# The output's residual added by TensorE instead of VectorE in a Mamba + FFN kernel, with all work places laid out anew

## The chip, the cores and the metric

The kernel runs on the 8 cores of one Trainium2 chip. Each core takes 4 of the 32 sequences (rows in the code); nothing is exchanged between cores. The metric is the device time in microseconds of the slowest core. Engines: PE is TensorE, DVE is VectorE, ACT is ScalarE, POOL is GpSimd, SP is SyncE, which issues most DMAs.

## The reference

```python
xn = layernorm(x)                        # x: 32 x 512 x 256, float32
# mamba block on xn (own layernorm, gain, shift)
xh = layernorm(xn) * g + b
xi, z = split(xh @ W_in)                 # 512 channels each
u  = silu(causal_conv4(xi) + conv_b)
dt_lo, B, C = split(u @ W_xp)            # 16, 16, 16
delta = softplus(dt_lo @ W_dt + dt_bias)
h_t = h_(t-1) * exp(delta_t * A) + (delta_t * u_t) * B_t   # 512 x 16 states, 512 time steps
y_t = sum_n h_t[n] * C_t[n] + u_t * D_skip
mamba = (y * silu(z)) @ W_out + xn
ffn = (silu(xn @ Wg.T) * (xn @ Wu.T)) @ Wd.T     # int weights / 127, hidden 768
out = x + mamba + ffn
```

So the output is `(x + xn) + y_gated @ W_out + hg @ W_d`. The term `x + xn` is the residual that the change is about.

## The kernel before, in words

A core works through 4 rows. A row has 4 channel tiles of 128 channels and 8 pairs of states for each tile: 32 steps a row, 128 in all, numbered g. One step is a chain over four engines on a 128 x 1024 tile (2 states x 512 time positions):

- ACT makes the decays `exp(delta * A)` (`decays`, L939, two instructions of 511 columns). It needs the exp table; DT (softplus) and the SILU stages need other tables, so each change of function set is a table load (L749).
- DVE or POOL makes the drive (L1105 on DVE, L1244 on POOL), as `STEP_KINDS` says by letter: `p` POOL into SBUF, `s` DVE into SBUF, `d` DVE into PSUM.
- DVE scans (L1135).
- POOL multiplies by C (`weigh`, L1231). A `j` in `WEIGH_JOINED` joins a step with the next into one instruction of twice the size.
- PE adds the weighted states up in PSUM by transposing products (`add_step`, L723).

`h` is a ring of 8 buffers: the drive or scan of step g waits until PE has summed step g - 8. The decays that go to SBUF have a ring of 4.

Around these steps stand the row's other stages: LN and LN2 (transposes of the normalised rows), XI and Z (the input product), TAP (convolution), XP, DT, DU, GATE, UP, DOWN (the FFN), YGATE, TURN (transposes of the gated y), OUT. There is no run-time scheduler. Four tables (`FIRST_PLAN` to `LAST_PLAN`) give for each stage and each engine a step number relative to its row; the stages of an engine are sorted by it and issued in that order between the steps. Negative numbers are places in the row before (for the first row, ahead of the first step), numbers above 32 in the row after; what lies past step 128 is issued after the last step, in sorted order. `DRIVE_SPOTS` does the same for the drives.

The output is made in two halves, each a bank of PSUM (`general`, only two of them, shared with all other stages). DOWN 0 and 1 fill half 0 with the FFN product, DOWN 2 and 3 half 1. OUT 0 and 1 (PE, L675 to L687) add `y_gated @ W_out` for channel tiles 0 to 2, OUT 2 and 3 for tile 3, and the last of these marks the bank filled. The residual is not kept on the chip: ACT's SUM stage makes `x + xn` in place, SP stores it to `out` (`spill`), reads it back into `RES` (`reload`; the memory of `XHT`) once the next row's XI and Z are done with that memory, and DVE's stage OUT (L1071 to L1077) adds bank and `RES` into `RES`. SP then stores `RES` (`store`). SP is one queue in program order: load of the next x, store, spill, reload, spread of B and C (`BC<-rows_out`).

In the last row OUT 1, TURN 3, OUT 2 and OUT 3 of PE come after step 127, in this order.

## Time and profile before

| what | value |
|---|---|
| time, median of 3 runs | 491.3 us (490.62 to 492.66) |
| the profiled execution | 489.23 us |
| its span on the slowest core (core 3) | 487.4 us |
| spans of the eight cores | 481.0 to 487.4 us |
| busy: PE, DVE, POOL, ACT | 454.7, 454.5, 430.7, 370.9 us |

The span runs from the first to the last instruction of a core. Busy time counts instructions of the engine itself, not waits, branches or the issue of DMAs. PE's busy time is a modelled one, in which instructions overlap. The granted clock is TensorE's, as a share of full speed.

### The profile page before, as it was taken

The numbers are of one execution on the slowest core, as the hardware profiler recorded it, in microseconds if no ns is written. First come the engines' busy times: TensorE is split into PE (matmuls) and PEld (weight loads), VectorE is DVE, ScalarE is ACT, GpSimd is POOL, SyncE is SP. The second block draws the span as 40 slices with busy tenths as digits, with TensorE's granted clock in tenths as the row PEclk, the third lists the DMA queues.
The fourth block names the chain that finished last, engine by engine and source line by source line (L and its number), as shares of the span: only waits on it lengthen the run. The fifth ranks groups of instructions, "written<-read, shape, count | busy, mean of one in ns | idle before, by whom it ended". The sixth has DMA issues, their size and how long they took to land.

```text
span 487.4 us, 6320 instructions; the slowest of 8 cores (481.0 to 487.4 us)
## 1 busy us (share of the span) xinstructions
PE 454.7 (93%) x2184; PEld 327.1 (67%) x2184; DVE 454.5 (93%) x362; ACT 370.9 (76%) x549; POOL 430.7 (88%) x185
## 2 busy tenths in 40 slices
PE   8989988999999998989799999999999898988886
PEld 7436756677568876476468876767657785646774
DVE  4768999899999999999999999999899999999994
ACT  3799999679997689599799679779898665675530
POOL 2307999999899999969899999999989999999991
PEclk9887886888888899999988888888888889899999
DMA  7678101001486511001278510100373902000001
GB/s 216 226 219 311 56 0 44 1 0 45 108 278 207 163 43 45 0 2 43 56 261 274 165 44 1 44 1 0 67 276 112 300 24 67 0 0 1 2 0 44
DMA packets 16800, 45.64 MB, mean 94 GB/s; under 512 B 1264, under 2 KB 11376, under 8 KB 12928
## 3 DMA queue, kind: packets, MB, share of 16 engines
q1 hardware_dynamic: 16480, 44.98, 29.5%
q8 instruction: 17, 0.28, 0.2%
q10 hardware_dynamic: 288, 0.26, 0.2%
q14 instruction: 15, 0.12, 0.1%
HBM read 39.99 MB, written 5.24 MB: 93 GB/s over the span
## 4 chain that ended last, share of the span: by engine, by line
POOL 34%; PE 31%; issue 13%; DVE 11%; ACT 8%; DMA 2%; POOLq 0%; DVEq 0%; ACTq 0%; SPq 0%
POOL h L1231 23%; POOL h L1244 8%; PE general L582 7%; DVE h L1135 7%; PE y_du L723 6%; PE general L589 6%; DVE drive L1105 3%; ACT L749 3%; PE general L611 2%; PE general L622 2%; ACT decay L939 2%; PE general L635 2%; PE y_du L703 2%; DMA BC<-rows_out 2%; ACT decay_p L939 1%
## 5 line engine op out<-in xcount | busy, mean ns | idle before, releaser
L1231 POOL TENSOR_TENSOR h<-h,BC 128x1024 f32<-128x1024 f32 (+1 forms) x110 | 296.0, 2715 | 9.9 <-DVE h L1135 9.5
L723 PEld LDWEIGHTS y_du<-eye,h 128*128 128x128 f32 x1024 | 129.9, 152 | 44.5 <-issue 22.1
L723 PE MATMUL y_du<-eye,h 128*128 128x128 f32 x1024 | 146.1, 296 | 13.8 <-POOL h L1231 11.4
L1135 DVE TENSOR_TENSOR_SCAN h<-decay,drive 128x1024 f32<-128x1024 f32 x66 | 150.2, 2276 | 2.3 <-issue 1.4
L1135 DVE TENSOR_TENSOR_SCAN h<-decay_p,h 128x1024 f32<-128x1024 f32 x60 | 136.4, 2274 | 2.8 <-POOL h L1244 1.4
L939 ACT ACTIVATE decay_p<-DELTA,negA 128x511 f32<-128x511 f32 x120 | 77.8, 681 | 34.1 <-DVE h L1135 33.7
L939 ACT ACTIVATE decay<-DELTA,negA 128x511 f32<-128x511 f32 x136 | 89.7, 711 | 0.7 <-DVE h L1135 0.6
L1105 DVE TENSOR_TENSOR drive<-y_du,BC 128x1024 f32<-128x1024 f32 x66 | 80.5, 1219 | 2.3 <-ACT y_du L889 1.5
L749 ACT ACT_TABLE_LOAD x50 | 64.2, 1283 | 2.5 <-PEq L1312 1.7
L1244 POOL TENSOR_TENSOR h<-YGT,BC 128x1024 f32<-128x1024 f32 x26 | 61.4, 2370 | 0.0
L582 PE MATMUL general<-XNT,W_u 128*128 128x512 f32 x96 | 51.3, 667 | 3.5 <-DVE HG L1038 3.3
L582 PE MATMUL general<-XNT,W_g 128*128 128x512 f32 x96 | 51.3, 672 | 1.0 <-ACT XN L742 1.0
L589 PE MATMUL general<-W_d,HG 128*128 128x256 f32 x192 | 51.0, 422 | 1.1 <-ACT YGT L742 0.9
L1244 POOL TENSOR_TENSOR h<-XC,BC 128x1024 f32<-128x1024 f32 x20 | 47.3, 2369 | 1.9 <-DMA BC<-rows_out 1.1
L589 PEld LDWEIGHTS general<-W_d,HG 128*128 128x128 f32 x192 | 39.8, 213 | 9.7 <-issue 2.6
L622 PE MATMUL general<-W_in,XHT 128*128 128x128 f32 x256 | 35.4, 301 | 0.8 <-DVE CPRE L1022 0.5
L622 PEld LDWEIGHTS general<-W_in,XHT 128*128 128x128 f32 x256 | 33.9, 215 | 3.1 <-issue 3.1
L1022 DVE SCALAR_TENSOR_TENSOR CPRE<-general,vecs,CPRE 128x511 f32<-128x511 f32 (+2 forms) x39 | 28.5, 744 | 6.3 <-ACT CPRE L806 5.4
L582 PEld LDWEIGHTS general<-XNT,W_u 128*128 128x128 f32 x96 | 18.6, 209 | 22.6 <-issue 16.2
L589 PE MATMUL general<-W_out,YGT 128*128 128x256 f32 x128 | 33.3, 412 | 0.3 <-ACT YGT L916 0.3
L582 PEld LDWEIGHTS general<-XNT,W_g 128*128 128x128 f32 x96 | 19.2, 215 | 19.8 <-issue 16.6
L611 PE MATMUL general<-XHT,W_in 128*128 128x512 f32 x56 | 29.3, 662 | 1.7 <-DVE CPRE L1022 1.1
(104 smaller groups left out, 450.4 us busy)
## 6 DMA issues: line engine op xcount, KB each, us to landing
BC<-rows_out SPq DMA_DIRECT2D x30, 1024.0 KB, 7.8
XHT<-out SPq DMA_DIRECT2D x4, 512.0 KB, 3.8
out<-XHT SPq DMA_DIRECT2D x8, 256.0 KB, 2.2
CPRE<-x SPq DMA_DIRECT2D x3, 512.0 KB, 11.1
out<-CPRE SPq DMA_DIRECT2D x3, 512.0 KB, 2.9
W_in<-w_in SPq DMA_DIRECT2D x2, 512.0 KB, 9.3
rows_out<-xp_rows SPq DMA_DIRECT2D x8, 128.0 KB, 3.6
HG<-w_gate SPq DMA_DIRECT2D x1, 768.0 KB, 8.8
```

The lines of the kernel that those rows point to most:

```text
L582: last = pe.matmul(bank[0:w.shape[-1], :], w, moving(c), start=(c == 0), stop=(c == tiles - 1))
L589: last = pe.matmul(bank[:, t * D:(t + 1) * D], moving(c)[:, (2 * half + t) * P:(2 * half + t + 1) * P], weight(c), start=(start and c == t ...
L611: last = pe.matmul(bank[:, :], W_in[:, c, i * P:(i + 1) * P], XHT[:, c, :], start=(c == 0), stop=(c == KD - 1))
L622: last = pe.matmul(bank[:, t * P:(t + 1) * P], XHT[:, c, t * P:(t + 1) * P], W_in[:, c, DI + i * P:DI + (i + 1) * P], start=(c == 0), stop ...
L723: last = pe.matmul(yT[:, t * P:(t + 1) * P], h[:, (STEPS * b + s) % H_RING, j, t * P:(t + 1) * P], eye[:, :], is_transpose=True, start=(pa ...
L749: act.preload_act_table_set(needed)
L939: last = nc.scalar.activation(place[:, j, 1:L], DELTA[:, tile, 1:L], ACT.Exp, scale=negA[:, tile, n:n + 1])
L1022: nc.vector.scalar_tensor_tensor(out=CPRE[:, i, j:L], in0=bank[:, 0:L - j], scalar=taps[:, i, K - 1 - j:K - j], in1=CPRE[:, i, j:L], op0=A ...
L1105: nc.vector.tensor_tensor(made, du_from.to_broadcast([P, 2, L]), b_from, ALU.mult).then_inc(drive_made, 1)
L1135: nc.vector.tensor_tensor_scan(h[:, g % H_RING, :, :].rearrange("p a b -> p (a b)"), decayed.rearrange("p a b -> p (a b)"), driven.rearran ...
L1231: nc.gpsimd.tensor_tensor(hs, hs, BC[:, n + 1 - steps:n + 1, 2:2 + states, :], ALU.mult).then_inc(weighted, steps)
L1244: nc.gpsimd.tensor_tensor(h[:, g % H_RING, :, :], du(tile).to_broadcast([P, 2, L]), BC[:, n, 0:2, :], ALU.mult).then_inc(pool_drive_made, 1)
```

## The change

1. PE adds the residual. In each OUT stage named by the condition, PE waits for the reload and issues one product of the identity with 512 columns of `RES` into the bank, eight in all. For rows 0 to 2 it stands in OUT 2 and 3, for the last row in OUT 0 and 1.
2. ACT copies the bank out to `RES` (eight copies of 128 x 512). In rows 0 to 2 the copy stands at the step that the table gives for DVE; in the last row 30 steps are added to it, which puts both copies behind everything else.
3. DVE's eight additions are no longer issued.
4. All plan tables, `STEP_KINDS`, `DRIVE_SPOTS` and `WEIGH_JOINED` have new values. Counts: POOL drives stay 46, DVE drives to SBUF 14 and to PSUM 68; joined steps go from 18 to 23; the changes of ACT's function set, read off the order, go from 50 to 48.

```diff
+SUM_BY_PE = (0, 1, 2, 3)
...
                 step = steps[ENGINES.index(engine)]
+                if name == "OUT" and i >= 2 and row in SUM_BY_PE and engine != "tensor":
+                    step = steps[ENGINES.index("vector")] + (30 if row == 3 else 0) if engine == "scalar" else None
...
                     bank, _ = fill_at["OUT", half, row]
+                    if row in SUM_BY_PE and late == (row < LAST):
+                        pe.wait_ge(reloaded, 16 * (row + 1))
+                        pe.matmul(general[bank][:, :], eye[:, :], RES[:, 2 * half:2 * half + 2, :].rearrange("p t d -> p (t d)"),
+                                  start=False, stop=False, skip_group_check=True)
                     last = half_product(general[bank], half, lambda c: W_out[:, c, :], lambda c: YGT[:, c, :], tiles,
                                         stop=bool(late))
...
+                elif name == "OUT":
+                    copy_out(name, i % 2, row, RES[:, 2 * (i % 2):2 * (i % 2) + 2, :].rearrange("p t d -> p (t d)"))
...
 FIRST_PLAN = {
...
-    ("DU", 0): (None, None, -11.6, None), ("DU", 1): (None, None, None, -3.7), ("DU", 2): (None, None, None, 9.4),
-    ("DU", 3): (None, None, None, 15.1), ("DIRECT", 0): (None, -34.5, None, None),
-    ("DIRECT", 1): (None, 3.9, None, None), ("DIRECT", 2): (None, 16.6, None, None),
-    ("OUT", 0): (32.3, None, None, None), ("OUT", 1): (34.3, None, None, None), ("OUT", 2): (34.6, None, 39.8, None),
-    ("OUT", 3): (35.2, None, 40, None), ("WARM", 0): (-109.5, None, None, None), ("DUP", 0): (None, 3, None, None),
+    ("XC3", 0): (None, 9.8, None, None), ("ZCOPY", 0): (None, 32.9, None, None), ("DU", 0): (None, None, -2.6, None),
+    ("DU", 1): (None, None, None, 0.6), ("DU", 2): (None, None, None, 11.1), ("DU", 3): (None, None, None, 18.5),
+    ("DIRECT", 0): (None, -33.5, None, None), ("DIRECT", 1): (None, -2.5, None, None),
+    ("OUT", 2): (34.6, None, 40.8, None), ("OUT", 3): (35.6, None, 41.7, None),
...
 SECOND_PLAN = {
...
-    ("TURN", 3): (32.2, 35.1, None, None), ("OUT", 0): (32.1, None, None, None), ("OUT", 1): (35.6, None, None, None),
-    ("OUT", 2): (34, None, 37.5, None), ("OUT", 3): (36, None, 39.9, None), ("DUP", 0): (None, -0.1, None, None),
+    ("OUT", 0): (32.1, None, None, None), ("OUT", 1): (34, None, None, None), ("OUT", 2): (33.3, None, 37.5, None),
+    ("OUT", 3): (35.9, None, 39.9, None), ("DUP", 0): (None, 1.6, None, None), ("DUP", 1): (None, 7.3, None, None),
...
 THIRD_PLAN = {
...
-    ("DT", 2): (-2.9, 0.7, None, None), ("DT", 3): (-0.7, 1, None, None), ("XC3", 0): (None, -0.1, None, None),
+    ("DT", 1): (-4.8, -1.7, None, None), ("DT", 2): (-2.3, 1, None, None), ("DT", 3): (-0.7, 1.7, None, None),
...
 LAST_PLAN = {
...
-    ("TURN", 2): (24.4, 27.9, None, None), ("TURN", 3): (48, 47.9, None, None), ("OUT", 0): (25.9, None, None, None),
-    ("OUT", 1): (46.1, None, None, None), ("OUT", 2): (54.1, None, 36.8, None), ("OUT", 3): (64.7, None, 46.5, None),
+    ("TURN", 2): (25.1, 27.9, None, None), ("TURN", 3): (46, 51.2, None, None), ("OUT", 0): (26.2, None, None, None),
+    ("OUT", 1): (33.4, None, None, None), ("OUT", 2): (59.8, None, 26.1, None), ("OUT", 3): (63.8, None, 42.2, None),
...
 WEIGH_JOINED = [
-    ["....j..j", ".....j..", ".......j", "......j."],
-    ["j.....j.", "..j.j..j", ".j......", ".......j"],
-    ["...j..j.", "......j.", ".....j.j", "....j..j"],
-    ["........", "j.j.....", ".j......", ".j.j...."],
+    ["....j..j", "......j.", "...j.j..", ".....j.."],
+    ["j.j...j.", "j...j...", ".j..j.j.", ".......j"],
+    ["......j.", "...j..j.", "........", ".......j"],
+    [".j...j..", "j.j.j..j", "..j.....", "..j....."],
```

The places that move matter by the order that they give. Read off the tables, in the order of issue:

| engine, stretch | before | after |
|---|---|---|
| POOL, start | DU 1, weigh 0, 1, 2, 3, drives 6, 10 | weigh 0, DU 1, weigh 1, 2, 3, drives 6, 10 |
| ACT, start | DT 0, DT 1, decays 0; later DUP 0, LN 0, DIRECT 1, SPREAD 3, decays 4 | DT 0, DT 1, DIRECT 1, decays 0; later DUP 0, LN 0, decays 4, SPREAD 3 |
| DVE, start to scan 24 | | unchanged |
| ACT, decays 40 to 42 | ZCOPY and NORM after decays 41 | decays 40, ZCOPY, OUT 2, decays 41, NORM, OUT 3, decays 42 |
| PE, sums 64 to 67 | 64, 65, OUT 2, DOWN 2, 66, DOWN 3, OUT 1, 67, OUT 3 | 64, DOWN 2, OUT 2, DOWN 3, 65, OUT 1, 66, OUT 3, 67 |
| ACT, decays 71 to 73 | 71, NORM, 72, GATE 0, ZCOPY, 73 | 71, ZCOPY, NORM, OUT 3, 72, 73 |
| ACT, DT of row 2 | DT 2, decays 65, DT 3, decays 66 | DT 2, DT 3, decays 66 |
| PE, after step 127 | OUT 1, TURN 3, OUT 2, OUT 3 | the same, OUT 1 with the residual's product |

## Rows read from the trace of the kernel before

**Rows 1.** The page: busy time of the engines, and the chain that ended last.
```profile
PE 454.7 (93%) x2184; PEld 327.1 (67%) x2184; DVE 454.5 (93%) x362; ACT 370.9 (76%) x549; POOL 430.7 (88%) x185
...
POOL 34%; PE 31%; issue 13%; DVE 11%; ACT 8%; DMA 2%; POOLq 0%; DVEq 0%; ACTq 0%; SPq 0%
```
**Rows 2.** Busy time by stretch: cores 3 and 7.
```profile
core 3: us, PE busy (x) PEld busy (x) DVE busy (x) ACT busy (x) POOL busy (x), PEclk, DMA share, GB/s
...
60.00:100.00 40.00, 35.99 (x171) 26.00 (x170) 36.47 (x29) 34.68 (x59) 39.39 (x18) 0.76 0.04 14
...
260.00:300.00 40.00, 40.00 (x190) 31.98 (x189) 39.52 (x33) 31.08 (x53) 39.63 (x18) 0.81 0.40 128
...
sum 488.00, PE 454.74 PEld 327.08 DVE 454.55 ACT 370.93 POOL 430.68; mean PE 37.90 PEld 27.26 DVE 37.88 ACT 30.91 POOL 35.89
...
core 7: us, PE busy (x) PEld busy (x) DVE busy (x) ACT busy (x) POOL busy (x), PEclk, DMA share, GB/s
...
sum 488.00, PE 410.99 PEld 292.87 DVE 453.63 ACT 369.77 POOL 430.48; mean PE 34.25 PEld 24.41 DVE 37.80 ACT 30.81 POOL 35.87
```
**Rows 3.** Spans and mean granted clock of cores 3 and 7.
```profile
core 3: 487.4 us, clock 0.867
...
core 7: 481.0 us, clock 0.989
```
**Rows 4.** Groups by line, forms apart: busy us, mean ns, idle before them.
```profile
L1231 POOL TENSOR_TENSOR h<-h,BC 128x1024 f32<-128x1024 f32 x91 | 213.6, 2368 | 4.8 <-DVE h L1135 4.6
...
L1231 POOL TENSOR_TENSOR h<-h,BC 128x2048 f32<-128x2048 f32 x18 | 81.7, 4545 | 5.0 <-DVE h L1135 4.9
...
L939 ACT ACTIVATE decay_p<-DELTA,negA 128x511 f32<-128x511 f32 x120 | 77.8, 681 | 34.1 <-DVE h L1135 33.7
L749 ACT ACT_TABLE_LOAD x50 | 64.2, 1283 | 2.5 <-PEq L1312 1.7
...
L611 PE MATMUL general<-XHT,W_in 128*128 128x512 f32 x56 | 29.3, 662 | 1.7 <-DVE CPRE L1022 1.1 <-ACT XHT L797 0.5
...
L742 ACT ACTIVATE HG<-general 128x512 f32<-128x512 f32 x24 | 14.0, 587 | 11.3 <-PE general L582 11.3
...
L1077 DVE TENSOR_TENSOR XHT<-general,XHT 128x512 f32<-128x512 f32 x8 | 5.4, 678 | 4.2 <-PE general L589 4.2
```
**Rows 5.** DVE in order of time around row 1's additions: start, length.
```profile
282.67 0.67 DVE L1077 TENSOR_TENSOR XHT<-general,XHT 128x512 f32<-128x512 f32 x1
283.25 2.28 DVE L1135 TENSOR_TENSOR_SCAN h<-decay,drive 128x1024 f32<-128x1024 f32 x1
...
289.47 2.29 DVE L1135 TENSOR_TENSOR_SCAN h<-decay,drive 128x1024 f32<-128x1024 f32 x1
```
**Rows 6.** The start in order of time: ACT, POOL, then DVE.
```profile
35.11 1.02 ACT L863 ACTIVATE BC<-decay_p 128x1024 f32<-128x1024 f32 x1
...
38.23 0.72 ACT L899 ACTIVATE direct<-XC,vecs 128x512 f32<-128x512 f32 x1
...
39.12 1.26 POOL L1206 TENSOR_TENSOR XC<-DELTA,XC 128x512 f32<-128x512 f32 x1 [21.28 <-ACT direct L899]
...
70.53 0.69 DVE L1070 TENSOR_TENSOR YGT<-y_du,Z 128x512 f32<-128x512 f32 x1 [0.58 <-PE y_du L723]
...
77.79 2.29 DVE L1135 TENSOR_TENSOR_SCAN h<-decay,drive 128x1024 f32<-128x1024 f32 x1 [1.07 <-issue]
```
**Rows 7.** PE's OUT 3 and ACT's decays 72 in row 1.
```profile
286.13 1.23 PE L589 MATMUL general<-W_out,YGT 128*128 128x256 f32 x4
...
286.39 1.32 ACT L939 ACTIVATE decay<-DELTA,negA 128x511 f32<-128x511 f32 x2
```
**Rows 8.** The end in order of time.
```profile
478.65 2.75 PE L589 MATMUL general<-W_out,YGT 128*128 128x256 f32 x12
...
482.10 1.99 PE L589 MATMUL general<-W_out,YGT 128*128 128x256 f32 x8 [0.25 <-ACT YGT L916]
...
484.13 0.69 DVE L1077 TENSOR_TENSOR XHT<-general,XHT 128x512 f32<-128x512 f32 x1 [0.17 <-PE general L589]
```

More of the change, by code:

```diff
@@ new lines @@
+    ("XSILU", 0): (None, -53.9, None, None), ("ZSILU", 0): (None, 11.9, None, None),
[4 rows of a table added]
+    ("DIRECT", 0): (None, -33.5, None, None), ("DIRECT", 1): (None, -2.5, None, None),
+    ("DIRECT", 2): (None, 15.6, None, None), ("DIRECT", 3): (None, 26.5, None, None),
+    ("GATE", 0): (-7.4, 6.2, None, None), ("GATE", 1): (4.3, 10.3, None, None), ("GATE", 2): (4.9, 11.4, None, None),
+    ("GATE", 3): (10.4, 15.1, None, None), ("GATE", 4): (17.3, 20.7, None, None),
+    ("GATE", 5): (17.4, 20.7, None, None), ("FFNSILU", 0): (None, 23.8, None, None),
@@ new lines @@
+    ("TURN", 0): (10, 13.3, None, None), ("TURN", 1): (17.6, 20.9, None, None), ("TURN", 2): (27.5, 33.2, None, None),
+    ("TURN", 3): (32.8, 36.4, None, None), ("OUT", 0): (32.7, None, None, None), ("OUT", 1): (34.6, None, None, None),
+    ("OUT", 2): (34.6, None, 40.8, None), ("OUT", 3): (35.6, None, 41.7, None),
+    ("WARM", 0): (-105.6, None, None, None), ("DUP", 0): (None, 3.4, None, None), ("DUP", 1): (None, 9, None, None),
+    ("DUP", 2): (None, 15.3, None, None), ("DUP", 3): (None, 22.9, None, None), ("INTS", 0): (None, None, -14, None),
@@ L114 @@
-    ("TAP", 8): (None, None, -15.9, None), ("TAP", 9): (None, None, -15.9, None),
-    ("TAP", 10): (None, None, -15.8, None), ("TAP", 11): (None, None, -15.6, None),
+    ("NORM", 0): (None, -20.1, None, None), ("XN", 0): (None, -20.1, None, None),
+    ("SUM", 0): (None, -18.7, None, None), ("SUM", 1): (None, -19, None, None), ("SUM", 2): (None, -17.7, None, None),
[12 rows of a table added]
+    ("DIRECT", 1): (None, 2.1, None, None), ("DIRECT", 2): (None, 16.2, None, None),
+    ("DIRECT", 3): (None, 20.2, None, None), ("GATE", 0): (4.6, 10.3, None, None), ("GATE", 1): (6, 11.4, None, None),
@@ L141 @@
-    ("DOWN", 2): (34.2, None, None, None), ("DOWN", 3): (36.3, None, None, None),
-    ("YGATE", 0): (None, None, 11.1, None), ("YGATE", 1): (None, None, 17.5, None),
-    ("YGATE", 2): (None, None, 26.5, None), ("YGATE", 3): (None, None, 33.3, None),
-    ("TURN", 0): (8.9, 12.6, None, None), ("TURN", 1): (18.9, 22.4, None, None),
-    ("TURN", 2): (29.5, 33.8, None, None), ("TURN", 3): (33.3, 35.6, None, None),
-    ("OUT", 0): (34.3, None, None, None), ("OUT", 1): (37.1, None, None, None), ("OUT", 2): (36.5, None, 39, None),
@@ new lines @@
+    ("SUM", 2): (None, -18.1, None, None), ("SUM", 3): (None, -17.4, None, None),
[5 rows of a table added]
+    ("XSILU", 0): (None, -13, None, None), ("ZSILU", 0): (None, -3.3, None, None),
[4 rows of a table added]
+    ("DIRECT", 0): (None, -4.6, None, None), ("DIRECT", 1): (None, 2.8, None, None),
+    ("DIRECT", 2): (None, 15, None, None), ("DIRECT", 3): (None, 23, None, None), ("GATE", 0): (4.4, 9.9, None, None),
+    ("GATE", 1): (4.7, 10.1, None, None), ("GATE", 2): (8.4, 12, None, None), ("GATE", 3): (8.7, 12.5, None, None),
+    ("GATE", 4): (14.6, 17.4, None, None), ("GATE", 5): (16.9, 20.7, None, None),
@@ new lines @@
+    ("YGATE", 2): (None, None, 26.2, None), ("YGATE", 3): (None, None, 33.9, None),
+    ("TURN", 0): (11.2, 14.6, None, None), ("TURN", 1): (18.9, 22.4, None, None),
+    ("TURN", 2): (29.2, 33.8, None, None), ("TURN", 3): (33.3, 35.3, None, None),
+    ("OUT", 0): (33.3, None, None, None), ("OUT", 1): (36.8, None, None, None), ("OUT", 2): (33.8, None, 37, None),
+    ("OUT", 3): (37, None, 41.6, None), ("DUP", 0): (None, -0.2, None, None), ("DUP", 1): (None, 6.8, None, None),
+    ("DUP", 2): (None, 16.6, None, None), ("DUP", 3): (None, 23, None, None), ("VAR", 0): (None, -24.5, None, None),
@@ new lines @@
+    ("SUM", 2): (None, -18.7, None, None), ("SUM", 3): (None, -19.7, None, None),
[6 rows of a table added]
+    ("XSILU", 0): (None, -12, None, None), ("ZSILU", 0): (None, -0.1, None, None),
[4 rows of a table added]
+    ("DIRECT", 0): (None, -5.1, None, None), ("DIRECT", 1): (None, 4.6, None, None),
+    ("DIRECT", 2): (None, 20.7, None, None), ("DIRECT", 3): (None, 45.1, None, None),
+    ("GATE", 0): (7.1, 11.3, None, None), ("GATE", 1): (7.3, 11.5, None, None), ("GATE", 2): (8.3, 13.9, None, None),
+    ("GATE", 3): (8.8, 14.2, None, None), ("GATE", 4): (9.8, 15.4, None, None), ("GATE", 5): (11.7, 18.1, None, None),
```

146 lines of the change are left out of this document (62 added, 84 removed), and 82 rows, old and new, of tables (DRIVE_SPOTS, FIRST_PLAN, LAST_PLAN, SECOND_PLAN).

## The prediction

> **What bounds the kernel now.** I read the spans of the cores first, then the busy time of the engines, then the same by stretch, then the chain of waits, and last the order of time at the places that the change touches.
>
> No engine stands out: PE and DVE are each busy 93% of the span and POOL 88%; only ACT has room, at 76% [rows 1]. The chain that ended last is spread just as widely: POOL 34%, PE 31%, DVE 11%, ACT 8%. Busy shares alone can't say which of PE and DVE binds, but the cores can. Core 3 and core 7 run the same program; core 3 had the clock at 0.867 of full, core 7 at 0.989 [rows 3]. Core 3's PE was busy 454.74 us and core 7's 410.99 us, 43.75 us less, while DVE was busy 454.55 and 453.63 us [rows 2]. The spans differ by 6.4 us. So a microsecond of PE work costs about 6.4 / 43.75 = 0.15 us of span, since PE mostly works into the slack that the ring of eight `h` buffers gives it. Between 260 and 300 us core 3's DVE is busy 39.52 of 40 us and POOL 39.63 [rows 2]: behind the start these two are the limit, in turns, and a microsecond taken from DVE's own list should be worth nearly one as long as POOL can follow. The exception is 60 to 100 us, where DVE reaches only 36.47 us.
>
> **The change part by part.** The sum is made against the profiled execution: 489.23 us with a span of 487.4 us, so 1.8 us lie around the span. It is 2.1 us under the median of the runs, 491.3 us; I carry the difference over to the median.
>
> *DVE's additions.* Eight take 5.4 us of busy time [rows 4]. Six lie in the body (rows 0 to 2), two at the end. In the body what counts is start to start: 282.67 to 283.25 us is 0.58 us before the next scan can begin [rows 5]. Six by 0.58 is 3.5 us off DVE. The two at the end belong to the tail, below. Bounds: nothing, if another engine takes over in each of the three rows, to 6 x 0.68 = 4.1 us. I take 3.5.
>
> *PE's products.* The trace has no product of the identity with 512 columns in this place; the nearest row has the same shape and type: 56 instructions of 128 x 512 keep PE busy 29.3 us, 0.52 us each (their mean length of 662 ns overlaps the next) [rows 4]. Seven lie in the body, 3.7 us of PE. At 0.15 they cost 0.5 us, which I round up to 0.6; bounds 0 and 3.7 us, the upper one if PE is the limit at all seven places. Their wait for the reload is nothing new in kind: DVE needed the same reload, and PE reaches OUT 2 about five steps of some 3.6 us before DVE did; SP issued it earlier than either needed it, since it depends on XI and Z of the next row, which lie over ten steps ahead. If it were late, all of PE's sums behind it would stand.
>
> *ACT's copies.* Six in the body. The same copy of another bank takes 587 ns (24 in 14.0 us) [rows 4]: 3.5 us more of ACT. Against it, two table loads fewer at 1.283 us each take 2.6 us off [rows 4]. Net 0.9 us. What hides it: ACT stood 33.7 us waiting for DVE's scan before decays that go to PSUM [rows 4]. I count nothing for the work. The order is another matter: ACT's queue is in order, the decays stand behind the copy, the copy waits for PE's OUT, and DVE's scan waits for the decays. That is the price of rivals C and D.
>
> On this part the trace and the Trainium skill disagree. The page "ScalarE: Activation LUTs", section "Rules for kernel authors", says that adds belong on VectorE rather than ScalarE, budgets about 0.3 us and 0.83 ns per element for an activation and some 2.7 us for a change of table set. By it a copy would be 0.73 us, six 4.4 us, and the two loads 5.4 us, so ACT's list would get 1.0 us shorter rather than 0.9 us longer. The rows have 0.587 and 1.283 us, and with ACT's slack neither changes the sum.
>
> *POOL's start.* POOL's first step work is DU 1 at 39.12 us, which waited for ACT's DIRECT 1 of 38.23 us; only after it comes weigh 0 [rows 6]. Weigh 0 needs the third spread, which ended at 35.11 + 1.02 = 36.1 us. Now weigh 0 goes first, and DU 1 no longer waits, as DIRECT 1 comes before decays 0. Weigh 0 runs in what was idle; weigh 1 needs the fourth spread, which I put at 41.1 us. So weigh 1 ends near 43.5 us instead of 45.1 (39.12 + 1.26 + two of 2.37): 1.6 us for POOL. DVE stood 0.58 + 1.07 = 1.65 us at 70 and 78 us [rows 6], on the chain behind POOL. Bounds 0 and 1.65; I take 1.0 us gained. Against this, DIRECT 1 ahead of decays 0 delays ACT by 0.6 us, partly hidden behind the first scans; I count 0.3 us (bounds 0 and 0.7).
>
> *Joined steps.* Five more joins save 2 x 2368 - 4545 = 191 ns each [rows 4], 1.0 us of POOL. A join also holds the first of its two steps back by a step, which delays PE's sum. I count nothing; bounds 1.0 gained and 1.0 lost.
>
> *The tail.* After step 127 PE issues OUT 1 from 478.65 us; TURN 3, ACT's copies, OUT 2 and 3 (482.10 to 484.09 us) and the last addition (484.13 us, 0.69 us) hang on it [rows 8]. OUT 1 gets the residual product, 0.5 us. The addition becomes a copy that is 0.1 us shorter. Tail: 0.4 us longer; bounds 0 and 0.8.
>
> *The rest of the layout.* Dozens of places move by a step or less. No row prices them; I take 0, with 2 us either way.
>
> Sum: -3.5 + 0.6 - 1.0 + 0.3 + 0.4 = -3.2 us. The profiled execution would be 486.0 us, the median 488.1 us.
>
> **The rivals.**
>
> *B, more than the sum.* The layout also clears other idle time. For it: the merged DT 2 and DT 3 of row 2 takes two loads (2.6 us) out of one place, and the joins and the start can pay in full: -3.5 - 1.65 - 2.6 - 1.0 + 0.6 = -8.1 us, 483.2 us. Against it: DVE is already busy 39.52 of 40 us there [rows 2], so an earlier ACT has next to nothing to give.
>
> *C, the gain stops at PE's OUT in row 1.* PE is busy 40.00 of 40 us between 260 and 300 us at a clock of 0.81 [rows 2]. PE's OUT 3 ended at 287.4 us, the decays 72 ran from 286.39 us, and scan 72 began at 289.47 us [rows 5, 7]. Now the copy stands ahead of these decays. PE's list up to OUT 3 loses one sum (about 1.05 us, moved behind) and gains two products (1.05 us), so it ends at 287.4 again, the copy at 288.0, the decays at 289.3: scan 72 starts where it did, and what rows 0 and 1 and the start gained is lost on the cores with the lower clock. Left are row 2's 1.2 us less the tail's 0.4: 490.5 us. Against it: PE itself starts this stretch earlier if the start and row 0 gained. POOL as limit gives about the same: it is busy 39.63 of 40 us, and if it can't follow, only the idle time that it spent waiting for DVE scans, 4.6 + 4.9 us over the whole run [rows 4], is there to be gained.
>
> *D, slower: ACT held behind PE's OUT.* Place: the six copies. The decays that follow have a margin; the smallest is in row 1, where decays 72 ended at 287.7 us and scan 72 began at 289.47, 1.8 us [rows 5, 7]. If ACT is held longer than that past its old place, DVE stops for the rest, and the next row's XN, LN and XI behind it start late too. At 4 us late in each row, that is 3 x 2.2 = 6.6 us lost; with 3.5 gained and 0.4 in the tail, +3.5 us: 494.8 us. It decides from about 3 us of hold, where loss and gain balance. For it: PE is full there. Against it: in rows 0 and 2 ACT runs further ahead of the scans.
>
> **How the numbers follow.** Forecast A 0.45, B 0.14, C 0.26, D 0.15. Within 0.5% (2.5 us, what a measurement of this kernel can tell from no change) means 488.8 to 493.8 us. A itself spans 486.3 to 489.8, so 0.07 of it counts as no change and 0.38 as faster; B is all faster; C gives 0.03 faster and 0.23 the same; D 0.03 the same and 0.12 slower. Faster 0.55, the same 0.33, slower 0.12. The range runs from 484.0 (between A and B) to 492.5 us (C with the run-to-run spread above it, and the near part of D).
>
> **What would show it.** DVE's busy time at 449.1 us and its idle time in the body no larger; POOL's weigh 0 near 36.5 us and DVE without the waits of 70 and 78 us; PE's residual products at about 0.5 us each; ACT's copies at 0.59 us with 48 table loads; PE's stretch between the last sum and TURN 3 0.5 us longer. C would show as a scan that waits for ACT's decays behind OUT 3 of row 1 on cores with a low clock but not on the others; D as DVE waiting for ACT's decays by microseconds in every row. The forecast is wrong if DVE's idle time grows by more than a microsecond, or if POOL's does not shrink while DVE's list does.

## The result, and the profile after

The changed kernel takes 492.73 us (median of 20 runs, 491.20 to 495.13), the kernel before on the same chip 491.18 us (20 runs, 489.62 to 492.66). The ratio is 1.0032, with a 95% interval of 1.0022 to 1.0042: a small loss, where 3.2 us of gain were forecast. The time also lies 0.2 us outside the range.

The page of the changed kernel, taken on core 5 (profiled execution 492.77 us): busy us, share of the span, instructions of each engine, and two groups of its list.

```profile
span 490.6 us, 6348 instructions; the slowest of 8 cores (487.5 to 490.6 us)
...
PE 461.7 (94%) x2200; PEld 332.0 (68%) x2200; DVE 450.3 (92%) x354; ACT 371.8 (76%) x555; POOL 430.1 (88%) x180
...
L756 ACT ACT_TABLE_LOAD x48 | 61.6, 1283 | 2.5 <-PEq L1321 1.7
```

Beside [rows 1]: DVE's list became 4.2 us shorter (454.5 to 450.3), ACT's 0.9 us longer, POOL's stayed, and PE's grew by 7.0 us (454.7 to 461.7, on cores at 0.867 and 0.863; from core 3 to core 3 it is 5.5 us, 454.7 to 460.2, at 0.867 and 0.871). The forecast had 3.7 us for the seven products of the body and 0.5 us for the one in the tail. So the first thing to see is that PE pays more than the forecast. One product, read below, takes twice what was assumed.

Next the clock. In this execution all eight cores had 0.863 to 0.872 of the full clock; in the profiled execution of before, cores 0 to 3 had that and core 7 had 0.989 [rows 3]. So core 3 is compared with core 3, at 0.871 and 0.867:

```profile
core 3: 489.7 us, clock 0.871
```

By stretch, core 3 of the changed kernel (columns as in [rows 2]):

```profile
60.00:100.00 40.00, 36.17 (x183) 26.99 (x182) 38.84 (x30) 34.36 (x58) 40.00 (x18) 0.79 0.04 14
...
260.00:300.00 40.00, 40.00 (x187) 31.33 (x186) 35.84 (x29) 26.98 (x49) 36.97 (x17) 0.81 0.31 102
```

Between 60 and 100 us DVE rose from 36.47 to 38.84 us of 40 and POOL from 39.39 to 40.00: the start does what it should. Between 260 and 300 us PE is full as before and at the same granted clock of 0.81, but DVE fell from 39.52 to 35.84 and POOL from 39.63 to 36.97. More than the whole lead is given back in this stretch. The starts of single scans say it step by step (start in the changed kernel less start in the kernel before, core 3, from the order of time of DVE in both traces):

```
scan      0     16    32    40    48    56    64    72    80    96    104   112   120   end of span
us      +0.8  -1.7  -1.4  -2.0  -1.0  -2.3  -2.1  +0.5  +0.5   0.0  -0.8  +1.2  +1.2   +2.3
```

Core 3 leads by 2.1 us at scan 64 and is 0.5 us late at scan 72. It loses another 2.0 us between scans 104 and 112, in row 2's end, and 1.1 us in the tail. Not all of the 2.0 us is waiting: core 4 of changed_c (below), with a clock of 1.00 up to 410 us, loses 1.1 us between the same scans.

The place of the first loss, in order of time: PE around OUT 3 of row 1 (start, length).

```profile
281.52 3.33 PE L592 MATMUL general<-W_out,YGT 128*128 128x256 f32 x12
284.68 1.22 PE L730 MATMUL y_du<-eye,h 128*128 128x128 f32 x8
285.73 1.23 PE L689 MATMUL general<-XHT,eye 128*128 128x512 f32 x2
286.78 1.23 PE L592 MATMUL general<-W_out,YGT 128*128 128x256 f32 x4
```

ACT, whose queue holds the copy ahead of decays 72:

```profile
285.08 0.85 ACT L777 ACTIVATE shifts<-neg_rstd,moments 128x2 f32<-128x2 f32 x4
288.04 0.60 ACT L749 ACTIVATE XHT<-general 128x512 f32<-128x512 f32 x1 [2.11 <-PE general L592]
288.54 2.55 ACT L948 ACTIVATE decay<-DELTA,negA 128x511 f32<-128x511 f32 x4
```

And DVE:

```profile
267.29 0.69 DVE L1079 TENSOR_TENSOR YGT<-y_du,Z 128x512 f32<-128x512 f32 x1 [1.68 <-PE y_du L730]
...
285.92 2.28 DVE L1144 TENSOR_TENSOR_SCAN h<-decay_p,h 128x1024 f32<-128x1024 f32 x1
289.95 2.29 DVE L1144 TENSOR_TENSOR_SCAN h<-decay,drive 128x1024 f32<-128x1024 f32 x1 [1.75 <-issue]
```

PE is without a gap, so its OUT 3 ends at 288.0 us, where the old one ended at 287.4 [rows 7]. ACT has been idle for 2.11 us when the copy can start. The first two of the four decays end at about 288.54 + 1.3 = 289.8 us (two take 1.32 us in [rows 7]), and scan 72 starts at 289.95 us. DVE stood 1.75 us for it; the profile names no releaser ("issue"), but the end of these decays fits to about 0.15 us. Two things are seen at once: the chain is that of rival C, and the products are twice as long as assumed. One product is the line with x2: two instructions, and 1.05 us from its start to the next line's.

The 1.75 us are less than half of it. DVE's first line above shows a wait of 1.68 us at scan 66, and 0.52 us follow at 269.64 us. So between 260 and 300 us DVE is idle 4.16 us (40 less 35.84), before 0.48 us. The 3.7 us more, less the 1.2 us of the two additions that are gone, are 2.5 us, and the scans show 2.6 us from 64 to 72. The waits at scan 66 come ahead of OUT 3; whose they are is shown by layout_only.

The waits of core 3, by engine and by what ended them (us in total, times, longest):

```profile
POOL h L1240 <- ACT BC L870: 19.1, 2, 18.3
ACT XHT L749 <- PE general L592: 14.6, 7, 5.0
```

ACT's copies wait 14.6 us for PE in seven places; the longest two are in row 2, in order of time of ACT:

```profile
393.39 0.60 ACT L749 ACTIVATE XHT<-general 128x512 f32<-128x512 f32 x1 [4.75 <-PE general L592]
...
406.53 0.60 ACT L749 ACTIVATE XHT<-general 128x512 f32<-128x512 f32 x1 [5.02 <-PE general L592]
```

### The profile page after: what moved, and what is told of

It reads as the page before. It is cut to its first block and busy times, and to the rows that moved or that the text cites. A ratio compares the mean times of both kernels' runs of the same rounds, so it can differ in the third digit from the quotient of the medians.

```text
span 490.6 us, 6348 instructions; the slowest of 8 cores (487.5 to 490.6 us)
## 1 busy us (share of the span) xinstructions
PE 461.7 (94%) x2200; PEld 332.0 (68%) x2200; DVE 450.3 (92%) x354; ACT 371.8 (76%) x555; POOL 430.1 (88%) x180
## 5 line engine op out<-in xcount | busy, mean ns | idle before, releaser
L1240 POOL TENSOR_TENSOR h<-h,BC 128x1024 f32<-128x1024 f32 (+2 forms) x105 | 296.1, 2843 | 33.4 <-ACT BC L870 19.1
L730 PEld LDWEIGHTS y_du<-eye,h 128*128 128x128 f32 x1024 | 132.3, 153 | 35.3 <-issue 26.5
L756 ACT ACT_TABLE_LOAD x48 | 61.6, 1283 | 2.5 <-PEq L1321 1.7
L585 PE MATMUL general<-XNT,W_u 128*128 128x512 f32 x96 | 52.8, 688 | 4.6 <-DVE HG L1047 4.4
L585 PE MATMUL general<-XNT,W_g 128*128 128x512 f32 x96 | 49.7, 657 | 2.2 <-ACT HG L749 0.9
L592 PE MATMUL general<-W_out,YGT 128*128 128x256 f32 x128 | 34.8, 423 | 0.3 <-ACT YGT L925 0.3
L592 PEld LDWEIGHTS general<-W_out,YGT 128*128 128x128 f32 x128 | 26.9, 214 | 8.7 <-issue 4.6
```

The source lines that it names most:

```text
L585: last = pe.matmul(bank[0:w.shape[-1], :], w, moving(c), start=(c == 0), stop=(c == tiles - 1))
L592: last = pe.matmul(bank[:, t * D:(t + 1) * D], moving(c)[:, (2 * half + t) * P:(2 * half + t + 1) * P], weight(c), start=(start and c == t ...
L730: last = pe.matmul(yT[:, t * P:(t + 1) * P], h[:, (STEPS * b + s) % H_RING, j, t * P:(t + 1) * P], eye[:, :], is_transpose=True, start=(pa ...
L756: act.preload_act_table_set(needed)
L1240: nc.gpsimd.tensor_tensor(hs, hs, BC[:, n + 1 - steps:n + 1, 2:2 + states, :], ALU.mult).then_inc(weighted, steps)
```

## The experiments

Ten kernels, the changed one among them, ran in eighteen runs beside the result's. They form five groups; each group shares its chip and its runs of the kernel before. All ratios are to the kernel before on the same chip, with 95% intervals.

| kernel | clock of most cores | ratio |
|---|---|---|
| changed kernel (the result) | 0.87 | 1.0032 [1.0022, 1.0042] |
| layout_only | mixed, 0.87 to 0.98 | 1.0054 [1.0033, 1.0075] |
| adds_only | mixed | 1.0200 [1.0159, 1.0241] |
| last_row_dve | mixed | 1.0012 [0.9990, 1.0035] |
| start_order | mixed | 0.9976 [0.9964, 0.9989] |
| rows_0_2 | 0.97 | 0.9980 [0.9959, 1.0001] |
| product_early, product_early_b | 0.97 | 0.9968 [0.9957, 0.9979], 0.9961 [0.9949, 0.9974] |
| best, tail_start_c (one kernel) | 0.97 | 0.9974 [0.9961, 0.9988], 0.9970 [0.9958, 0.9981] |
| changed_again, changed_c | 0.97 | 0.9972 [0.9946, 0.9998], 0.9954 [0.9931, 0.9977] |
| no_product, _b, _c, _d | 0.97 | 0.9966 [0.9946, 0.9985], 0.9945 [0.9927, 0.9963], 0.9954 [0.9941, 0.9967], 0.9952 [0.9925, 0.9979] |
| combined, _c, _d | 0.97 | 0.9947 [0.9927, 0.9967], 0.9952 [0.9939, 0.9965], 0.9946 [0.9931, 0.9962] |

### The parts of the change: adding alone, layout alone

**adds_only** is the old layout with PE's products and ACT's copies, the copies at DVE's old places.

```diff
+SUM_BY_PE = (0, 1, 2, 3)
...
+                if name == "OUT" and i >= 2 and row in SUM_BY_PE and engine != "tensor":
+                    step = steps[ENGINES.index("vector")] + (30 if row == 3 else 0) if engine == "scalar" else None
```

> The residual products and ACT copies in the old layout (ACT's copies at the steps of the old table). Theory 1: PE busy up by 7 to 8 us, ACT waits for OUT, no start gain: 1.003 to 1.010 of the kernel before. Theory 2: 3.5 us off DVE pay: 0.993 to 0.998.

Measured 498.82 us against 490.50, 2.0% slower, outside both expectations. ACT of core 3 in row 2, in order of time:

```profile
401.33 0.60 ACT L749 ACTIVATE XHT<-general 128x512 f32<-128x512 f32 x1 [7.00 <-PE general L592]
401.83 0.71 ACT L906 ACTIVATE direct<-XC,vecs 128x512 f32<-128x512 f32 x1
404.06 0.60 ACT L896 ACTIVATE y_du<-XC 128x512 f32<-128x512 f32 x1 [1.52 <-POOL XC L1215]
```

and DVE at the same time:

```profile
398.28 2.26 DVE L1144 TENSOR_TENSOR_SCAN h<-decay,drive 128x1024 f32<-128x1024 f32 x1
404.77 1.23 DVE L1114 TENSOR_TENSOR drive<-y_du,BC 128x1024 f32<-128x1024 f32 x1 [4.23 <-ACT y_du L896]
```

The copy holds ACT's queue for 7.00 us behind PE's OUT 2; behind it stand `direct`, then the copy of the next drive's factor (L896), and DVE's drive stops for 4.23 us. This is rival D in the pure form: the copy is 0.6 us of work, and what it holds back costs seven times that.

**layout_only** is the changed kernel with the additions left on DVE.

```diff
-SUM_BY_PE = (0, 1, 2, 3)
+SUM_BY_PE = ()
...
-    ("OUT", 2): (59.8, None, 26.1, None), ("OUT", 3): (63.8, None, 42.2, None),
+    ("OUT", 2): (59.8, None, 38, None), ("OUT", 3): (63.8, None, 46.5, None),
```

> The changed kernel's layout with DVE's additions kept (no residual product, no ACT copy; the last row's two additions stand behind YGATE 3). Theory 1 (PE: each residual product is two matmuls of 0.52 us, 8.4 us of PE in all, and ACT, held behind OUT, hands the delay on to DVE): PE busy near 453 us, no scan idle of over 1 us at row 1's OUT, the start's gain of 1.7 us kept, so 0.994 to 0.999 of the kernel before. Theory 2 (the layout itself loses, the new additions are harmless): 1.003 to 1.010.

Measured 492.95 us, 0.54% slower. ACT of core 3 in front of row 2:

```profile
264.69 0.69 ACT L881 ACTIVATE DELTA<-general,vecs 128x512 f32<-128x512 f32 x1 [1.84 <-PE general L585]
267.84 0.69 ACT L881 ACTIVATE DELTA<-general,vecs 128x512 f32<-128x512 f32 x1 [2.47 <-PE general L585]
268.55 1.28 ACT L756 ACT_TABLE_LOAD   x1
```

DT 2 and DT 3 stand together and save two table loads, but both wait for PE, 4.3 us together, and the decays stand behind them. DVE waits 1.64 us at scan 66, for PE's sums, and again 0.52 us:

```profile
268.89 0.69 DVE L1079 TENSOR_TENSOR YGT<-y_du,Z 128x512 f32<-128x512 f32 x1 [1.64 <-PE y_du L730]
```

These are the changed kernel's waits of 1.68 and 0.52 us at the same scan, in a kernel without one product or copy. So the larger part of DVE's new idle time in row 1 is there with the layout alone, and it depends on the clock too. Core 3, then core 5, from 260 to 300 us (columns as above):

```profile
260.00:300.00 40.00, 39.62 (x190) 31.64 (x189) 37.64 (x32) 27.38 (x50) 37.14 (x18) 0.81 0.35 112
```
```profile
260.00:300.00 40.00, 34.65 (x180) 26.15 (x178) 39.76 (x33) 28.50 (x53) 39.71 (x18) 0.91 0.30 96
```

Against core 3 of the kernel before, core 3 loses 1.9 us between scans 64 and 72, and core 5 gains 0.3 us. A second loss lies in row 0's end and shows at either clock. From scan 40 to scan 48 core 3 goes from 2.5 us early to 0.8 us late, and core 5 loses 3.2 us. Of this, 0.6 us are only one addition, which stands behind scan 40 in this layout and ahead of it in the old one; the waits there are 1.43 us for decays and 0.51 us for PE (1.31 and 0.51 us on core 5).

The expectation's theory 2, that the layout itself loses, is the one that the time bears out. With DVE's additions in it the layout loses 2.5 us; the moved additions took 0.4% off that (last_row_dve, below), and without the layout they cost 2%. Neither part gains by itself.

### The last row's products

**last_row_dve** has the products in rows 0 to 2 and leaves the last row's two additions on DVE.

```diff
-SUM_BY_PE = (0, 1, 2, 3)
+SUM_BY_PE = (0, 1, 2)
```

(and the two places of OUT 2 and OUT 3 as in layout_only)

> The changed kernel, but the last row's two additions are DVE's again, as before. Theory 1: from the last sum to the end 1.0 us shorter than in the changed kernel (two matmuls of 0.51 us in OUT 1 gone, addition 0.1 us longer than the copy), and 1 us less PE at step 121: 1.000 to 1.002 of the kernel before. Theory 2 and my own forecast of one matmul: 0.4 us shorter, 1.002 to 1.003.

Measured 490.88 us, ratio 1.0012. It is on the same chip as layout_only, so products and copies in rows 0 to 2 are worth 2.1 us there, and the ratio lies where theory 1 had it. But its profile is worth more than its ratio, since in this one execution cores of the same program had different clocks in the same stretch. Spans and mean clocks of two of them:

```profile
core 1: 488.6 us, clock 0.921
...
core 5: 483.7 us, clock 0.874
```

Core 1, 260 to 300 us (columns as above):

```profile
260.00:300.00 40.00, 40.00 (x187) 31.33 (x186) 35.85 (x29) 27.13 (x50) 36.99 (x17) 0.81 0.31 99
```

Its ACT and then its DVE, in order of time:

```profile
288.01 0.60 ACT L749 ACTIVATE XHT<-general 128x512 f32<-128x512 f32 x1 [2.12 <-PE general L592]
```
```profile
289.91 2.29 DVE L1144 TENSOR_TENSOR_SCAN h<-decay,drive 128x1024 f32<-128x1024 f32 x1 [1.74 <-issue]
```

Core 5, the same stretch, then the copy, then scan 72:

```profile
260.00:300.00 40.00, 35.27 (x195) 26.72 (x194) 39.76 (x31) 31.12 (x58) 40.00 (x19) 1.00 0.28 92
```
```profile
282.49 0.57 ACT L749 ACTIVATE XHT<-general 128x512 f32<-128x512 f32 x1
```
```profile
284.44 2.26 DVE L1144 TENSOR_TENSOR_SCAN h<-decay,drive 128x1024 f32<-128x1024 f32 x1
```

With TensorE at 0.81 of its clock PE is full, the copy waits 2.12 us, and DVE is busy 35.85 us; with it at 1.00 the copy waits for nothing and DVE is busy 39.76 us. All cores divide so: cores 0 and 1 had 0.81 there (DVE 36.24 and 35.85), cores 2 to 7 had 0.98 to 1.00 (DVE 39.76 each). The mean clock doesn't say it: core 5's is lower (0.874) than core 1's (0.921), but its slow stretches lie elsewhere, and it is 4.9 us faster. In the kernel before, the same stretch at the same 0.81 still let DVE be busy 39.52 us [rows 2]. So the low clock alone doesn't cost this; the change and the low clock together do. DVE's idle time in these 40 us sorts the parts, all at 0.81: 0.48 us before, 2.36 us with the layout alone, 4.16 us with layout, products and copies.

**rows_0_2** goes one step further and leaves row 1's additions on DVE too (`SUM_BY_PE = (0, 2)`).

> The changed kernel with rows 1 and 3 added by DVE again, rows 0 and 2 by PE and ACT. If row 1 is where the gain goes back on cores with a low clock (scans 64 to 72 lose 2.6 us there, while cores at full clock gain 1.5 in the same steps): 0.996 to 1.000 of the kernel before, at least 1 us better than with row 1 by PE. If the layout alone does it: 1.001 to 1.004.

Measured 486.22 us against 487.01, ratio 0.9980, on a chip with nearly all cores at 0.97. At that clock row 1 isn't in need of relief, and taking its products out gains nothing over the changed kernel (0.9954 to 0.9972, on other chips). At the low clock, where row 1 loses, it wasn't measured.

### The product itself

**no_product** leaves out the product alone; PE's wait for the reload and ACT's copies stay. The output lacks the residual.

```diff
-                        pe.matmul(general[bank][:, :], eye[:, :], RES[:, 2 * half:2 * half + 2, :].rearrange("p t d -> p (t d)"),
-                                  start=False, stop=False, skip_group_check=True)
```

> The changed kernel with the eight residual products left out, waits and ACT copies kept (the residual is left out of the output). Theory 1 (each product is two matmuls, about 1.05 us of PE at 1.2 GHz-heavy stretches, and PE's lateness at OUT is what takes the gain back): PE busy 8 us lower, the waits of scan 72 gone or under 0.5 us on cores with a low clock, tail 1.0 us shorter: 0.991 to 0.996 of the kernel before. Theory 2 (the layout's order loses, the products cost little): 0.999 to 1.003.

**product_early** puts the product into OUT 0 and 1 in every row, ahead of the sum instead of just before the bank is handed over.

```diff
-                    if row in SUM_BY_PE and late == (row < LAST):
+                    if row in SUM_BY_PE and not late:
```

> The changed kernel, but in rows 0 to 2 the residual product stands in OUT 0 and 1 instead of OUT 2 and 3, so it is no longer the last thing ahead of the fill that ACT waits for. Theory 1 (PE's total is what counts where PE is full): row 1 unchanged at a low clock, 1.001 to 1.004 of the kernel before. Rival (only the latency between TURN 3 and the fill counts): each fill 1 us earlier, 0.997 to 1.000.

They gave 485.18 and 485.25 us against 487.01: 0.9966 and 0.9968. The first lies just outside the range of its theory 1, the second below both of its. Both were faster than before, which neither the result nor last_row_dve had been, and the clocks were the first difference to be seen: 0.96 to 0.98 on nearly all cores. So the changed kernel itself had to be run beside them.

> The changed kernel itself, run beside the three below so that all share one chip and its clock. The last set ran on a chip whose cores had 0.96 to 0.98 of full clock where the first set had 0.87. Theory 1 (the loss is PE's at the lower clock): 1.002 to 1.004 of the kernel before if this chip's slowest cores show about 0.87, 0.996 to 1.000 if they show 0.96. Theory 2 (the layout's order, whatever the clock): 1.003 at either.

> The changed kernel with the residual products left out (the residual is left out of the output), again, beside the changed kernel. Theory 1: at a clock of 0.87 4 us or more below the changed kernel, of which 1.0 in the tail; at 0.96 only the tail and the odd wait, 1 to 2 us. Theory 2: 1 us below at either clock.

Changed 0.9972, no_product 0.9945, product_early 0.9961, in one group; in the next, changed_c 0.9954 and no_product_c 0.9954. At 0.97 the unchanged file that had lost 0.32% gains 0.28% and 0.46%, and its eight products cost 1.6 us (486.03 - 484.48) and 0.7 us (485.49 - 484.79), with intervals of the two ratios that overlap. changed_again and no_product_b came out as their theory 1 has it for such a clock. The place of the product isn't told from its old place.

Core 4 of changed_c, 260 to 300 us:

```profile
260.00:300.00 40.00, 35.26 (x187) 26.13 (x186) 39.76 (x32) 31.25 (x58) 40.00 (x18) 1.00 0.32 104
```

The line is that of core 5 of last_row_dve: PE has 4.7 us free, and POOL is the engine without a gap, at 40.00 of 40 us.

Every execution lists span and mean clock of each core. The medians, without the executions in which one half of the chip was slowed (number of cores in brackets):

```
kernel                         clock under 0.885    over 0.95
before                         487.7 us (44)        482.6 us (56)    group of layout_only
before                         486.4 us (4)         483.3 us (276)   group of no_product
before                                              483.4 us (180)   group of changed_again
before                         486.8 us (4)         483.6 us (94)    group of changed_c
changed                        488.9 us (116)       481.3 us (8)     the result
changed_again                                       481.7 us (84)
changed_c                                           481.6 us (64)
no_product                     486.6 us (3)         480.7 us (72)
start_order                    486.2 us (32)        483.2 us (20)    group of layout_only
layout_only                    490.3 us (13)        486.5 us (6)     group of layout_only
last_row_dve                   485.5 us (40)        481.4 us (20)    group of layout_only
```

Low clock goes with 3.1 to 5.1 us more for a core of the kernel before, and with 7.6 us for a core of the changed kernel (488.9 against 481.3). At the high clock the change takes 1.7 and 2.0 us off a core of the same chip. At the low one the medians differ by 1.2 to 2.5 us the other way, but between chips.

The last two rows say that a low mean clock by itself doesn't reverse the order. On one chip last_row_dve, with six products, has 485.5 us at the low clock against 487.7 us of the kernel before, and still the two kernels take about the same time. Its 40 cores fall into two kinds, 22 at 483.3 to 485.8 us and 18 at 486.9 to 490.5 us, and the slowest core sets the time. In its profiled execution the cores with a low clock while PE is full in row 1 (0 and 1) are the slowest, and cores 4 and 5, with a lower mean and the low stretch later, are not; for the other executions the place of the stretch isn't on record. The layout with DVE's additions loses at both clocks: 2.6 us at the low one, and 3.9 us at the high one (six cores).

Two more groups, the one with changed_c and the one with no_product_d, were meant to find no_product on a chip at 0.87.

> The changed kernel with the eight products of the identity left out (waits and copies stay; the residual is missing from the output). Where this chip grants its cores about 0.87 of the clock: theory (the products' 1.05 us each on a full PE are what turns the gain into a loss) expects a ratio of 0.996 to 0.998, against 1.0032 of the changed kernel at that clock. The rival (the copies on ACT and the layout lose it, whatever PE does) expects 1.001 to 1.004. On a chip at 0.96 and above both expect 0.9945 to 0.9965, as before.

Both again had 0.96 and more: 0.9952 for no_product_d. Only three cores of one execution of no_product had 0.84 to 0.85. They took 486.6 us, no better than the 486.4 us of before at 0.87 on that chip. One of them, core 3, between 260 and 300 us:

```profile
260.00:300.00 40.00, 38.11 (x183) 27.93 (x183) 38.34 (x31) 29.64 (x56) 38.84 (x18) 0.85 0.31 95
```

DVE has 38.34 us, between the 35.84 us with the products and the 39.52 us of before. ACT's copy ahead of decays 72, and then scan 72:

```profile
284.39 0.57 ACT L747 ACTIVATE XHT<-general 128x512 f32<-128x512 f32 x1
```
```profile
286.68 2.26 DVE L1142 TENSOR_TENSOR_SCAN h<-decay,drive 128x1024 f32<-128x1024 f32 x1
```

The copy stands at the same place in ACT's order and waits for nothing, and scan 72 doesn't wait either. What is left are waits of 0.86 and 0.59 us at scan 66, where the layout alone waits too. Against core 3 of the kernel before, this core leads by 2.8 us at scan 64 and still by 2.8 us at scan 72, where the changed kernel goes from 2.1 us early to 0.5 us late. So with the products gone row 1 keeps its lead at a low clock. The core leads by 3.4 us at scan 112 and loses it behind that: its clock stays at 0.85 or below to the end, where core 3 of before has 1.00 from 420 us on. So its whole time doesn't price the products, though it is 2.3 us under the 488.9 us of the changed kernel. The clock is 0.85 and not 0.81 here, so it isn't a clean pair.

### Start and tail

**start_order** is the kernel before with two places changed: weigh 0 ahead of DU 1 on POOL, and DIRECT 1 ahead of decays 0 on ACT.

```diff
-    ("DU", 1): (None, None, None, -3.7)
+    ("DU", 1): (None, None, None, 0.6)
-    ("DIRECT", 1): (None, 3.9, None, None)
+    ("DIRECT", 1): (None, -2.5, None, None)
```

> The kernel before with two places moved and nothing else: POOL's DU 1 of row 0 behind weigh 0, ACT's DIRECT 1 ahead of decays 0. If the start is where the changed kernel led by 1.7 us at 100 us: a lead of 1.5 us at scan 16, kept to the end: 0.996 to 0.998. Rival: the lead is eaten in row 1, where PE is full: 0.999 to 1.001.

Measured 489.08 us against 490.50, ratio 0.9976, as expected. This step of the sum holds alone. POOL of core 3:

```profile
36.23 2.35 POOL L1231 TENSOR_TENSOR h<-h,BC 128x1024 f32<-128x1024 f32 x1 [18.35 <-ACT BC L863]
38.54 1.27 POOL L1206 TENSOR_TENSOR XC<-DELTA,XC 128x512 f32<-128x512 f32 x1
```

Weigh 0 starts at 36.23 us, where DU 1 alone had started at 39.12 [rows 6].

The gain hangs on the clock. Core 7 of the kernel before, at 1.00, has neither of the waits at 70 and 78 us, and from 60 to 100 us its DVE is already busy 39.51 us, where core 3 had 36.47 at 0.76 [rows 2]. In the table of medians start_order takes 1.5 us off a core with a low clock and nothing off one with a high clock.

**best** (run again as tail_start_c) adds OUT 1 of the last row at step 27.45 instead of 46.1, so that it is done before the last sums.

> The kernel before with the start's two places moved and, in the last row, PE's OUT 1 moved from behind step 127 to ahead of the sum of step 123, where PE stood idle for 1.49 us. From the rows of the tail: TURN 3 no longer waits 2.75 us of OUT 1 behind the last sum; YGATE's two halves end at 479.6 us, TURN began at 481.24: 1.5 to 2.0 us off the tail, and 1.2 off the start: 0.992 to 0.995. Rival (the late sums of steps 123 to 127 move by as much as OUT 1 takes): 0.997 to 0.999.

PE of core 1 at the end:

```profile
469.23 2.75 PE L589 MATMUL general<-W_out,YGT 128*128 128x256 f32 x12
...
473.13 4.42 PE L723 MATMUL y_du<-eye,h 128*128 128x128 f32 x32
478.06 0.77 PE L658 MATMUL drive<-eye,YGT 128*128 128x128 f32 x4 [0.52 <-DVE YGT L1068]
```

TURN 3 now waits 0.52 us for DVE, no longer for OUT 1, which stood behind step 127 [rows 8]. From scan 127 to the end core 1 takes 10.8 us, core 3 of before 12.6. On the whole 0.9974 and 0.9970, where 0.992 to 0.995 was expected: the gain is that of the rival. start_order and best weren't run on one chip, so the share of the tail isn't told apart by the ratios. These 1.8 us are more than the 1.2 and 1.3 us of the whole, so at this clock no share of the start is seen.

**combined** is the changed kernel with the product early, the last row's additions on DVE and OUT 1 of the last row at 28.4.

> The changed kernel with the products of rows 0 to 2 in OUT 0 and 1, the last row's additions by DVE, and the last row's OUT 1 on PE ahead of the sum of step 124 instead of behind step 127. The tail falls by 1.0 us (product), by 1.5 to 2.0 us (OUT 1 moved), so 3 us below the changed kernel at either clock: 0.995 to 0.998 of the kernel before at 0.87, 0.990 to 0.994 at 0.96. Rival (the tail's gain is taken back by the later sums): 1 us below the changed kernel.

> The changed kernel with the product ahead of the sum's other products, the last row's addition on DVE and OUT 1 of the last row five steps earlier. At a clock of about 0.87: theory (three of the loss's parts are mended: the product after the wait and the two of the tail, some 1.8 us) expects 0.997 to 1.000; the rival (at that clock PE's six products in the body decide alone) expects 1.001 to 1.003. On a chip at 0.96 and above both expect 0.995, as before.

Measured 484.83, 485.24 and 484.28 us: 0.9947, 0.9952 and 0.9946 at the high clock. It beats the kernel before by 0.5% there, and by its cores also the changed kernel: 480.6 to 480.8 us (160 cores) against 481.3 to 481.7. combined was expected 3 us below the changed kernel and is 1.2 us below it (484.83 and 486.03 us on one chip), the 1 us of its rival. At 0.87 it wasn't seen. The one version shown to be faster where many cores have a low clock is start_order.

## Why the prediction was wrong

**The step that failed: PE's products.** "0.52 us each" was one instruction, and a product is two. The row that it rests on has 56 instructions of 512 columns [rows 4], and the code issues 28 such products there (in each row 4 channel tiles by 2 blocks of `W_in`; in row 0 half of them go to another bank), each in float32. The pair takes 1.05 us from start to start at a granted clock of 0.81 (285.73 to 286.78 us) and 0.87 us at 1.00 (480.01 to 480.88 us, in the tail):

```profile
480.01 1.02 PE L689 MATMUL general<-XHT,eye 128*128 128x512 f32 x2
480.88 2.75 PE L592 MATMUL general<-W_out,YGT 128*128 128x256 f32 x12
```

The page "FP8 and Floating Point Precision" of the Trainium skill, section "TensorE Precision Notes", says that a true float32 product makes four passes through the array. Four passes over 512 columns are 2048 columns, at 2.4 GHz an estimate of 0.85 us; the trace agrees, with 0.87 us at a clock of 1.00.

So PE's list grew by 5.5 to 7.0 us, not by the 4.2 us of the forecast (3.7 in the body, 0.5 in the tail). The size isn't all: eight products of 1.05 us at that slope would cost 1.3 us in place of 0.6, and the forecast would still be a gain. The slope of 0.15 us of span for one us of PE, taken from the spans of two cores, was used in a place where it doesn't hold. It is a mean over stretches in which PE had slack and others in which it had none, and the change put two products into a stretch where PE was busy 40.00 of 40 us [rows 2]. The prediction's own text had that row, and used it for rival C alone. There the products make the copy late, and with it the decays: 1.75 us of DVE's idle time, which is gone in no_product (at 0.85).

**What came instead: rival C, with more in it.** C had OUT 3 end at 287.4 us, the copy at 288.0, the decays at 289.3 and scan 72 where it was (289.47 us). The trace has 288.0, 288.64 and about 289.8, and scan 72 at 289.95 us. The mechanism, the place and the dependence on the clock are C's; its size was too small, since it counted half of the products' time and nothing for the layout's own 2.2 us of waits at scan 66. That its 490.5 us lies nearer to the measured 492.73 us than the forecast's 488.1 does is partly luck: of DVE's 3.7 us of new idle time in this stretch 1.75 us are C's. C also took row 2 for safe ("ACT runs further ahead of the scans"). It isn't: ACT's copies wait 4.75 and 5.02 us there, and 2.0 us go between scans 104 and 112, of which 1.1 us go at a high clock too. Which of the two copies sets the rest wasn't tried.

**D** is what the adding does in the old layout (7.00 us of hold, 2.0% slower). In the new layout ACT's waits in row 2 are longer than 3 us, but D counted from 3 us past the old place of the decays, and DVE waits only 0.95 us behind the second copy. D didn't decide.

**DVE's additions** (-3.5 us): they went, and at the high clock a gain is there in part: the changed kernel takes 1.5 and 1.6 us off the median. The start isn't seen to be its source, since start_order shows nothing at that clock. In the new layout, moving the six additions of the body is worth 2.1 us of time (last_row_dve against layout_only) and 4.8 to 5.1 us of a core's median; the layout takes most of it back. DVE's busy time was to be 449.1 us and is 450.3; its list can't be worth more than POOL lets through, and between 260 and 300 us POOL is busy 40.00 of 40 us where the clock is full. That fits the other half of rival C, "POOL as limit gives about the same"; no run took POOL's load down to show it.

**POOL's start** (-1.0): held for cores with a low clock. DVE's waits at 70 and 78 us [rows 6] are gone, and start_order alone gives 1.4 us of median, 1.2 by the ratio; at a high clock these waits weren't there to be gained.

**ACT's copies** (0.59 us, no cost of the work): 0.60 us and 48 table loads of 1283 ns, as forecast; it is the order that cost, not the work.

**The tail** (+0.4): 1.1 us. Core 3 takes 13.7 us from scan 127 to the end, before 12.6. The product is 0.87 us and not 0.5, and ACT's copies wait for PE:

```profile
483.88 0.66 ACT L925 ACTIVATE YGT<-drive 128x256 f32<-128x256 f32 x2 [12.44 <-PE drive L661]
485.49 0.60 ACT L749 ACTIVATE XHT<-general 128x512 f32<-128x512 f32 x1 [0.94 <-PE general L592]
486.35 0.60 ACT L749 ACTIVATE XHT<-general 128x512 f32<-128x512 f32 x1 [0.27 <-PE general L592]
```

**The rest of the layout** (0, with 2 us either way) is the second step that failed: no row priced it, and layout_only shows 2.5 us of loss, outside these bounds. A part of it is covered in the whole change, since the places were set for a DVE without additions. The merged DT stages, which rival B had as a gain of 2.6 us, stand in front of DVE's waits of 2.2 us at scan 66 on the cores at 0.81; on core 5 of layout_only, at 0.91, there is none. That the merge makes these waits, and not another of the layout's moves, wasn't tried by itself.

**The wait for the reload** was rightly taken as nothing: PE stands 0.0 us before the products.

**The mark that was named** ("wrong if DVE's idle time grows by more than a microsecond"): on core 3 DVE stands idle 14.9 us between scan 0 and scan 127, before 11.2. The other mark is met too: DVE's list shrank, and POOL's idle time didn't, since POOL is busy 0.6 us less in a span 2.3 us longer.

**What stays open.** At the low clock the changed kernel and no_product were never on one chip together. That the wait at scan 72 is the products' rests on the three cores of no_product at 0.85. How much of the 1.5 us of loss is theirs, and how much the layout's, isn't shown. The loss in row 2 is seen but wasn't taken apart. Why one chip grants 0.87 and another 0.97 to the same program, the runs don't show.

A rival stands beside all of this: the change may itself bring more cores to the low clock. In the result 116 of 144 cores of the changed kernel had under 0.885. Of the kernel before only one execution of that group has its cores on record, and there it is four of eight. On the chip of layout_only it is 44 of 184 for the kernel before, 13 of 48 for layout_only, 32 of 96 for start_order and 40 of 88 for last_row_dve. Since the slowest core sets the time, more such cores alone would make it longer. No run settles it.

## What to carry to other kernels

Before work is moved to another engine, count the instructions and not the rows of a group: a float32 product of 512 columns was two instructions and 0.87 to 1.05 us here, longer than the 0.68 us addition that it replaced. Price it by the stretch in which it lands, not by a slope over whole cores, and ask what stands behind the new instruction in its engine's queue: a copy of 0.6 us that waits for another engine holds everything behind it. Run a new order of work by itself before it is taken as free: here it lost 2.5 us. And look at the granted clock of every core before a difference of half a per cent is believed, since the same two kernels changed order between chips at 0.87 and at 0.97.
